# Replica loads reordered, the short product moved from first to fifth, its split moved to banks 25 and 28

**Profile.** How to read it: one execution, slowest core, us unless ns; L and a number is a source line. 1 busy time by engine, 2 the same in 40 slices (tenths; PEclk the granted TensorE clock), 3 DMA queues, 4 the chain that set the end, 5 groups by cost and what they waited for, 6 DMA issues and landing times.

```text
span 718.6 us, 10597 instructions
## 1 busy us (share of the span) xinstructions
PE 679.0 (94%) x2757; PEld 498.2 (69%) x2757; DVE 589.5 (82%) x2025; ACT 369.9 (51%) x1088; POOL 424.4 (59%) x396
## 2 busy tenths in 40 slices
PE   3897899999799999997999999999799999999998
PEld 2855576777577777776677776777577777768583
DVE  7666899999799999987895599999699999999400
ACT  2445365675446474756263164766446464646303
POOL 6458578647778787558687178545345454546400
PEclk8899899999999999999899999999999999999999
DMA  8623231002332220012231020002322212000000
GB/s 171 263 55 82 74 91 50 2 1 72 91 79 77 62 58 4 1 43 80 77 84 47 16 79 18 1 5 74 86 78 75 59 48 78 0 1 2 0 1 0
DMA packets 31274, 39.27 MB, mean 55 GB/s; under 512 B 11256, under 2 KB 16525, under 8 KB 30958
## 3 DMA queue, kind: packets, MB, share of 16 engines
q1 hardware_dynamic: 25280, 36.66, 17.2%
q0 software_dynamic: 4352, 1.12, 1.9%
q10 hardware_dynamic: 1582, 0.82, 0.8%
HBM read 10.09 MB, written 0.00 MB: 14 GB/s over the span
## 4 chain that ended last, share of the span: by engine, by line
PE 63%; DVE 14%; SPq 13%; DMA 4%; issue 3%; ACT 1%; DVEq 0%
PE y_ps L475 14%; PE y_ps L477 13%; PE y_ps L476 13%; SPq L350 12%; PE acc L457 11%; DVE prod L777 10%; PE z_ps L491 5%; PE g_ps L484 3%; DMA g_sum<-in_L_rec_W 2%; PE y_ps L599 2%; DVE z_ring L734 1%; DMA rep<-x_sb 1%; DVE x_tail L751 1%; DVE z L755 1%; SPq L332 1%
## 5 line engine op out<-in xcount | busy, mean ns | idle before, releaser
L777 DVE SCALAR_TENSOR_TENSOR prod<-y_ps,x_p,prod 128x128 f32<-128x128 f32 x1600 | 434.9, 340 | 41.4 <-PE y_ps L477 38.7
L928 ACT ACTIVATE prod<-y_ps,x_p 128x128 f32<-128x128 f32 x768 | 219.0, 368 | 265.1 <-PE y_ps L477 263.1
L475 PE MATMUL y_ps<-w_head,x_head 128*128 128x512 f32 (+1 forms) x640 | 304.3, 476 | 4.4 <-DVE prod L777 4.3
L386 POOL TENSOR_TENSOR prod<-prod 128x896 f32<-128x896 f32 x64 | 140.8, 2200 | 188.4 <-DVE prod L777 187.7
L476 PE MATMUL y_ps<-w_tail,x_head 128*128 128x512 f32 (+1 forms) x640 | 251.3, 393 | 0.0
L477 PE MATMUL y_ps<-w_head,x_tail 128*128 128x512 f32 (+1 forms) x640 | 250.4, 391 | 0.0
L376 POOL DMA_INDIRECT emb<-in_tbl,idx x136 | 137.6, 1011 | 50.7 <-issue 30.2
L475 PEld LDWEIGHTS y_ps<-w_head,x_head 128*128 128x128 f32 x640 | 121.8, 190 | 60.1 <-DVE prod L777 20.2
L476 PEld LDWEIGHTS y_ps<-w_tail,x_head 128*128 128x128 f32 x640 | 121.6, 190 | 43.8 <-issue 21.2
L477 PEld LDWEIGHTS y_ps<-w_head,x_tail 128*128 128x128 f32 x640 | 121.2, 189 | 26.4
L457 PE MATMUL acc<-z_ring,w_tiles 128*128 128x512 f32 x192 | 103.2, 623 | 18.3 <-DVE z_ring L734 18.3
(11 more groups left out here) (99 smaller groups left out, 326.0 us busy)
## 6 DMA issues: line engine op xcount, KB each, us to landing
rep<-x_sb SPq DMA_DIRECT2D x273, 78.0 KB
g_sum<-in_L_rec_W SPq DMA_DIRECT2D x2, 2496.0 KB, 12.9
rep<-x_sb SPq DMA_DIRECT2D x46, 64.0 KB, 2.0
emb<-in_tbl,idx POOLq DMA_INDIRECT x136, 3.1
rep<-x_sb SPq DMA_DIRECT2D x90, 22.0 KB
rep<-x_sb SPq DMA_DIRECT2D x15, 58.0 KB
rep<-in_W_top SPq DMA_DIRECT2D x1, 768.0 KB, 4.7
z_ring<-in_L_rec_W SPq DMA_DIRECT2D x1, 760.5 KB, 5.7
```

What stands on the lines that cost most here:

```text
L386: nc.gpsimd.tensor_tensor(buf[:, 0:7], buf[:, 0:7], buf[:, 7:14], ALU.add).then_inc(pool_done, 1)
L475: pe.matmul(dst, head, wh, start=True, stop=False)
L777: nc.vector.scalar_tensor_tensor(lane, src, x0_scalar(t, j), lane, ALU.mult, ALU.add).then_inc(dve_done, 1)
L928: nc.scalar.activation(prod[:, t % 2, i], y_ps[(t * BANKS + k) % SLOTS][:, m * H:(m + 1) * H], ACT.Copy, scale=x0_scalar(t, j)).then_inc(a ...
```

**Old kernel.**

| what | before |
|---|---|
| median of 3 runs | 721.16 us |
| profiled execution: time, span | 720.37 us, 718.6 us |
| TensorE matmul busy (PE) | 679.0 us, 94% |
| VectorE busy (DVE) | 589.5 us, 82% |
| ScalarE (ACT), GpSimd (POOL) busy | 369.9 us, 424.4 us |
| products on VectorE (L734): busy, idle before, releaser | 73.4 us, 17.3 us, all of it by DMA rep<-x_sb, 5 times |
| granted TensorE clock, 163 to 205 us and 314 to 357 us | 0.96 and 0.92 |
| granted TensorE clock, 205 to 242 us and 278 to 314 us | 1.00 and 1.00 |

**Reference program.**

```python
e = stack([tbl_f[ids[:, f]] for f in range(39)], axis=1)        # 512 x 39 x 16

def _cin_layer(X0, Xi, W, b):                                   # H = 128
    Wr = W.reshape(H, 39, Fi)                                   # Fi = 39, 128, 128
    return einsum('hjk,bjd,bkd->bhd', Wr, X0, Xi) + b[None, :, None]

x1 = _cin_layer(e, e, W0, b0);  x2 = _cin_layer(e, x1, W1, b1);  x3 = _cin_layer(e, x2, W2, b2)
z = concat([x1.sum(2), x2.sum(2), x3.sum(2), dense_ctx], 1)     # 512 x 400
h = max(z @ W_top1 + b_top1, 0);  h = max(h @ W_top2 + b_top2, 0);  y = h @ W_top3
```

**Patch.** Three things change. The products of a step (but for step 0, which has its own order) are made in the order 0, 1, 2, 3, S, 4, 5 at VectorE's banks 15, 16, 17, 18, 25, 26, 27, where it was S, 0, 1, 2, 3, 4, 5. The replicas are loaded in the same order, where S came last; this holds for step 0 too. ScalarE's heads of S go from bank 18 to bank 25 and VectorE's tail from bank 19 to bank 28. TensorE's places stay. Besides, in the prologue the masked rows of the small tables are laid out with the summed index innermost, so that the write is strided and the sum reads neighbours.

```diff
-L0_ORDER = (S,) + tuple(range(NT0))
+L0_ORDER = (0, 1, 2, 3, S, 4, 5)
 DVE_L0 = (15, 16, 17, 18, 25, 26, 27)
-ACT_STACK, DVE_STACK = 18, 19
+ACT_STACK, DVE_STACK = 25, 28
 PE_L0 = (19, 21, 22, 28, 29, 30, 31)
...
                 wait(sp, z_ready, (NT0 + 1) * (s - 1))
-                for t in range(0 if s > 0 else 1 + SPREAD, 2 + NT0):
-                    load_rep(s, t)
+
+                for t in (0, *(1 + t for t in L0_ORDER)):
+                    if s > 0 or t > SPREAD:
+                        load_rep(s, t)
...
                 nc.vector.tensor_tensor(
-                    masked[:, i % 3, 0:n * LOD].rearrange("p (f l d) -> p f l d", f=n, l=LO),
+                    masked[:, i % 3, 0:n * LOD].rearrange("p (f d l) -> p f l d", f=n, l=LO),
...
                 nc.vector.tensor_reduce(emb[:, every(SMALL_GROUPS[i])],
-                                        masked[:, i % 3, 0:n * LOD].rearrange("p (f l d) -> p f d l", f=n, l=LO),
+                                        masked[:, i % 3, 0:n * LOD].rearrange("p (f d l) -> p f d l", f=n, l=LO),
                                         AX.X, ALU.add).then_inc(small_made, 1)
```

**Outcome.** Run time went down by 3.4%.

The changed kernel takes 697.05 us (median of 4 runs, 695.06 to 697.69) beside 721.25 us before: a ratio of 0.9655, 95% interval 0.9627 to 0.9683. That is 24.2 us less. The profiled execution took 695.06 us, its span is 693.2 us, 25.4 us shorter than the span of before.

What follows compares the result with a forecast made beforehand. The prediction took TensorE to bound the main loop, except for four waits where VectorE stands still for replicas. Its terms, 18 + 5 - 2 + 1 = 22 us, took 721.2 to 699 us, range 694 to 706.

Steps and rivals of the forecast that it cites:

- The 23rd load comes 6.2 us ahead of the last, so all four waits vanish: 18 us: Ahead of steps 1, 4, 8 and 12: replicas arrive in time, giving TensorE back 6.0 + 3 x 4.0 = 18 us.
- A lower clock behind each wait, 5 us in all: Behind the four long waits: matmuls run at a lower granted clock, about 1 us or more each time, 5 us together.
- Minus 2 us, since VectorE, 82% busy, has its own work to get through: Deduction from the gains of waits and clock: some is not kept because VectorE has its own work, minus 2 us.
- The tail leaves the crowd at bank 19, product 0 is ready a bank earlier: 1 us: Quiet steps: tail's 0.68 us moves to bank 28, product 0 is ready one bank earlier; 1 us gained over all.
- The feared other side: Bank 31: late heads and tail hold TensorE about 1.5 us in 15 steps, 23 us, giving about 723 us; slower 0.02.
- The prologue's layout: nothing: Prologue: the layout shortens sums beside a longer weight load, and was given no gain.

**Why the prediction was right, and where its terms were off.**

**The cause.** The time before had four long waits of the products of the first layer for replicas, ahead of steps 1, 4, 8 and 12. The product S was made first and its replica was loaded last of 31, in a queue that issued one load every 0.78 us. VectorE stood still in them for 16.7 us and TensorE, behind it, for 17.4 us, and behind each of the four waits came 4 to 6 us at a granted clock of 0.50 to 0.66. After the change the products wait for no replica and TensorE for no product. That these waits are the main cause is shown by two single edits: with the loads alone put in the order of the products the kernel took 698.65 us, with the products and the split alone moved it took 699.12 us, both beside 721.47 us; either removes the waits and nearly the whole 24 us. Shortening the waits, with S loaded three loads sooner, gave 706.35 us beside the same 721.47 us.

**The 23rd load comes 6.2 us ahead of the last, so all four waits vanish: 18 us.** Right. The four waits add up to 17.4 us; three short waits of TensorE for a product, 0.9 us, are gone with them. The argument leaned on the loads; it did not see that moving the product S from bank 15 to bank 25 would have been enough by itself. The gains of the two halves don't add: they remove the same wait.

**A lower clock behind each wait, 5 us in all.** The mechanism was right and the term was sized too small. The prediction took it from one pair of matmuls, 2.08 us instead of 1.02 us, as if the slow stretch ended there; the four stretches of 0.50 to 0.66 add up to 8.3 us. Nor was every first pair slow: ahead of step 4 it took 1.13 us, and the clock fell behind it. With matmuls that nobody reads put into TensorE's four waits, and VectorE's waits left at 17.3 us, the kernel took 712.87 us beside 722.22 us: 9.3 us (by the interval 7 to 12) came back with the clock at 1.00 where it had been 0.50 to 0.66. The traces of the two kernels differ by 7.9 us up to the fourth product's matmul of step 15. The granted clock is a mean over a stretch, and 0.50 is the lower of the two levels, 1.2 GHz. The Trainium skill ("TensorE: Matmul & The Clock Gate", section "Part 1: The HAM clock gate") says that an idle array falls to 1.2 GHz. The traces agree: with S loaded three loads sooner the clock was 0.50 behind TensorE's wait of 3.9 us, and it stayed at 1.00 behind its wait of 1.5 us. Between these two lengths the runs leave it open: ahead of step 1 the kernel after stood still for 1.9 us and kept 1.00, and the kernel with the old load order and the products moved stood still for 1.9 us too, and its clock fell to 0.51.

**Minus 2 us, since VectorE, 82% busy, has its own work to get through.** The size fits, but by luck. TensorE's idle time ahead of a bank's first matmul rose from 4.4 to 6.3 us, and all of that is one wait of 1.9 us ahead of step 1: VectorE's second product there started just behind a sum of GpSimd's and took 2.63 us instead of 0.68 us. In the main loop behind it the idle time is 3.5 us before and after, so that VectorE's load cost nothing there.

**The tail leaves the crowd at bank 19, product 0 is ready a bank earlier: 1 us.** The first half was wrong. Moving heads and tail alone, on top of the ordered loads, changed nothing (698.45 and 698.65 us). The second half was right and sized too small. Making S fifth instead of first brings product 0 forward, and it is worth 3.7 us between the fourth products' matmuls of steps 1 and 15 (528.4 us with the loads in order alone, 524.7 us in the kernel after; one trace of each). In that stretch TensorE waited 1.3 us for a product and its weight loads 4.4 us with the loads in order alone, and neither waited in the kernel after. Against the kernel before, the steps without a long wait gained 2.5 us. The feared other side, a tail that comes too late for TensorE's product at bank 31, did not occur anywhere.

**The prologue's layout: nothing.** Neither confirmed nor refuted. The seven sums went from 6.5 to 4.2 us in total and the seven masked writes from 4.4 to 6.8 us. Alone it measured 720.65 us beside 722.22 us, by the interval 0.1 to 3.1 us less, but its trace is not shorter, so that a small gain stays open.

**What no term held.** The end of the kernel took 88.5 us instead of 87.1 us, with a granted clock of 0.85 where 0.91 was granted before, over the last 78 products of the third layer. Traces of single executions had 88.5 us with S fifth and in the kernel with the added matmuls, and about 87 us in the others; which of them an execution gets, and by what, is open.

The sum was 18 + 5 - 2 + 1 = 22 us; 24.2 us was measured. Between the two traces, 25.4 us apart, the same terms are 17.4 + 8.3 - 1.9 + 2.5, less 1.4 us at the end: 24.9 us. The clock's term was the one most too small, and part of that error was cancelled by the loss at the end, which no term held.

**What to carry to other kernels.**

Look at where in its queue a load stands, not only at how soon the queue starts: a consumer that comes first and is loaded last pays for the whole queue, and either order can be changed to mend it. Price an idle stretch of TensorE with the slow clock behind it, taken as the length of the slow stretch times what is missing from full clock, here 8.3 us on top of 17.4 us; the first matmuls behind the wait may still be at full clock. A wait of TensorE cut from 4.0 to 1.5 us gave back all of its clock part, but waits of 1.9 and 2.4 us did not do so reliably. Where a long wait can't be removed, matmuls that nobody reads may pay for themselves, as they did here with 9.3 us.

**What was not expected of the hardware.**

**A product on VectorE four times as long beside GpSimd.** The timeline of the kernel after, ahead of step 1:

```profile
67.49 2.10 POOL L388 TENSOR_TENSOR prod<-prod 128x896 f32<-128x896 f32 x1
67.52 2.63 DVE L736 TENSOR_TENSOR z_ring<-rep 128x512 f32<-128x512 f32 x1
...
71.25 0.50 PE L477 MATMUL y_ps<-w_head,x_head 128*128 128x512 f32 x1 [1.93 <-DVE prod L779]
```

GpSimd's sum starts 0.03 us ahead of a product that usually takes 0.68 us; the product ends 0.56 us after the sum does. It looks as if it had stood still until GpSimd was done, and TensorE lost 1.9 us by it. The kernel with the loads in order alone shows the same pair, 2.08 and 2.60 us, and there TensorE lost 2.4 us. No run moved the two apart, but the same pattern stands elsewhere in the kernel after:

```profile
212.85 0.73 POOL L392 TENSOR_TENSOR prod<-prod 128x256 f32<-128x256 f32 x1
212.99 1.14 DVE L736 TENSOR_TENSOR z_ring<-rep 128x512 f32<-128x512 f32 x1
```

This product started 0.14 us behind a shorter sum and ended 0.55 us after it, as the other ended 0.56 us after its sum. The Trainium skill ("SBUF — State Buffer", section "SBUF: two separate sides") says that a VectorE operation with two SBUF inputs and a GpSimd operation that reads SBUF take an exclusive lock on a shared port pair, and that the later one blocks for the whole instruction. These rows agree: both products have two inputs in SBUF, both sums read SBUF, and each product outlasted its sum by about the same time.

**Stride cost the same on either side of a tile.** VectorE's sum over 128x480 numbers took 0.969 us with the summed index 16 numbers apart and 0.620 us with it side by side; the write of as many, with PSUM as its source, took 0.656 us in order and 1.01 us with a step of 10 numbers. The layout of a tile that is written once and read once moved about 2.3 us from the one to the other.
